# A convolutional attention layer and an eight-expert MLP on one core: tile addresses, PSUM banks, waits, the passage between the stages, and the last image

### What does this kernel compute?

```python
# x: 16 images, 128 channels, 32 x 32 pixels, float32
x = x + conv_attention(ln_over_channels(x))   # qkv 128 -> 768; k = softmax over the pixels
                                              # out = w_out @ (context(k, v) @ q) + b_out
t = tokens(x)                                 # (16, 1024, 128)
n = ln_over_channels(t)
feat = mean(n, axis=0)                        # the mean of all 16 images
w = softmax(feat @ Wr + br)                   # (1024, 8): one weight for a pixel and expert
h = relu(bn1(n @ W1[e] + b1[e]))              # for each of 8 experts
h = relu(bn2(h @ W2[e] + b2[e]))
t = t + sum_e w[:, e] * (h @ Wo[e] + bo[e])
```

### Which lines change?

In the first 15 us TensorE multiplies a constant tile by itself: six times once that tile is set, before it waits for the identity, and five times after the transposes of image 1. A spacer ahead of the second stage's tiles grows by 56 floats a partition, so that they lie 224 bytes higher. Several waits of TensorE go. Ahead of the last image's context, layer work is split into halves and moved between its products; two chunks of the last norm go from GpSimd to ScalarE; one GpSimd subtraction of 128 x 1024 waits for the routing. Experts 0 and 1 are weighed from PSUM, a third routing row is spread by TensorE, and slot 4 is weighed before slot 3. At the end, layer 2 of the last slot goes to another pair of banks, the last subtraction goes to VectorE in two halves, the last bias addition is done five slots from the end, and the last image is added and stored in three pieces.

```diff
-    SPREAD = 2
+    SPREAD = 3
+    LAST_PIECES = [slice(0, BANK), slice(BANK, BANK + 256), slice(BANK + 256, PIXELS)]
+    MIDDLE = 6
-        sb("spacer_experts", [128, 16])
+        sb("spacer_experts", [128, 72])
...
         def _(pe):
-            pe.wait_ge(ident_loaded, 16)
...
+            pe.wait_ge(const_set, 1)
+            keep_running(6)
+            pe.wait_ge(ident_loaded, 16)
             rounds(pe, step)
...
+                if at(t, -1):
+                    keep_running(5)
...
+            def keep_running(count):
+                for _ in range(count):
+                    pe.matmul(p_late[:, 0:128], minus_mean[:], minus_mean[:], start=True, stop=True)
...
                     pe.wait_ge(m_lo_done, t)
-                    if f:
-                        pe.wait_ge(copy2_done, t - 1)
-                    else:
-                        pe.wait_ge(w1_shifted, 1)
...
-                pe.wait_ge(ln_done[1], image + 1)
-                pe.wait_ge(ctx_moved, image + 3 if not isinstance(image, int) else min(image + 3, IMAGES))
-                wait(pe, rows_moved, image)
+                if isinstance(image, int) and image > IMAGES - 4:
+                    pe.wait_ge(ln_done[1], image + 1)
+                    pe.wait_ge(rows_moved, image)
...
-                    pe.wait_ge(copy1_done, IMAGES if at(t, IMAGES - 1) else t + 2)
...
             pe.wait_ge(x1_done, IMAGES - 1)
+            half_layer1(p_k, 1, 0)
             pe.wait_ge(ctx_moved, IMAGES)
...
-            half_layer1(p_k, 1, 0)
+            half_layer1(p_k, 1, 1).then_inc(l1_done, 1)
...
-            half_layer1(p_k, 1, 1).then_inc(l1_done, 1)
+            pe.wait_ge(copy2_done, IMAGES - 1)
+            half_layer2(0)
             pe.wait_ge(m_lo_done, IMAGES)
             add_m(1)
-            layer2(0, 0)
+            half_layer2(1).then_inc(l2_done, 1)
...
+            pe.wait_ge(norm2_middle, 1)
...
             turn(p_k, lambda n: route[:, n, 1:2].to_broadcast([128, 128])).then_inc(spread, 1)
+            pe.wait_ge(z2_moved, EARLY)
+            turn(p_tok, lambda n: route[:, n, 2:3].to_broadcast([128, 128])).then_inc(spread, 1)
...
+            pe.wait_ge(spread_moved[2], 1)
             layer2(4, 4)
...
+                elif at(s, EARLY + 1):
+                    pe.wait_ge(h2w_done, EARLY)
+                elif not at(s, SLOTS - 1):
                     pe.wait_ge(h2w_done, s)
-                layer(z2, 1, k % EXPERTS, h1_hi[k % 2], h1_lo[k % 2], True, True).then_inc(l2_done, 1)
+                layer(z1[(k + 1) % 2] if at(s, SLOTS - 1) else z2, 1, k % EXPERTS, h1_hi[k % 2], h1_lo[k % 2],
+                      True, True).then_inc(l2_done, 1)
...
         # ScalarE
+            for n in range(norm2_split(IMAGES - 1), MIDDLE):
+                ins = nc.scalar.activation(xn2T[:, n, :], xT[:, n, :], ACT.Identity,
+                                           bias=ln[1][:, SHIFT, n:n + 1], scale=ln[1][:, RSTD, n:n + 1])
+            ins.then_inc(norm2_middle, 1)
...
-            act.wait_ge(spread, 1)
-            nc.scalar.copy(route_all[:, 0, :], p_late).then_inc(spread_moved[0], 1)
-            act.wait_ge(spread, 2)
-            nc.scalar.copy(route_all[:, 1, :], p_k).then_inc(spread_moved[1], 1)
             h2_high(0, 0)
+            keep_spread(2, p_tok)
+            keep_spread(0, p_late)
             act.wait_ge(bias_done, 1)
             nc.scalar.copy(bias_out, y).then_inc(bias_moved, 1)
             h2_high(1, 1)
+            keep_spread(1, p_k)
...
         # VectorE
+                if at(s, 0) or at(s, 1):
+                    dve.wait_ge(spread, s + 1)
+                    weights = (p_late, p_k)[s]
...
             weigh(2, 2)
+            weigh(4, 4)
             h1_low(5, 5)
             weigh(3, 3)
-            weigh(4, 4)
...
+            r = (SLOTS - 1) % RING
+            dve.wait_ge(h2_hi_done, SLOTS)
+            for n in range(2):
+                px = slice(BANK * n, BANK * (n + 1))
+                nc.vector.tensor_tensor(h2_lo[r][:, px], h2w[r][:, px], h2_hi[r][:, px].bitcast(F32),
+                                        ALU.subtract).then_inc(last_low_done, 1)
...
         # GpSimd
             shift_xs(1, 1)
+            pool.wait_ge(route_done, 1)
             split_low(1, 1)
...
-                if exists(s - 2):
+                if exists(s - 2) and not at(s, SLOTS + 1):
                     h2_low(s - 2, k - 2)
-                if k % EXPERTS == 7 and exists(s):
+                if k % EXPERTS == 7 and exists(s + EXPERTS):
                     bias_x1(image, k // EXPERTS)
+                if at(s, SLOTS - 5):
+                    bias_x1(IMAGES - 1, 1)
```

More of the change, by code:

```diff
@@ L197, in metaformer_kernel @@
         ln_done = [sem(f"ln_done{k}") for k in range(2)]
+        norm2_middle = sem("norm2_middle")
         norm1_done, norm2_last, feat_done = sem("norm1_done"), sem("norm2_last"), sem("feat_done")
@@ L252, in metaformer_kernel @@
         grown_done, route_done, routeT_done, routeT_moved = sem("grown_done"), sem("route_done"), sem("routeT_done"), sem("routeT_moved")
-        spread, spread_moved = sem("spread"), [sem(f"spread_moved{e}") for e in range(2)]
+        spread, spread_moved = sem("spread"), [sem(f"spread_moved{e}") for e in range(SPREAD)]
         bias_done, bias_moved, feat_most_moved = sem("bias_done"), sem("bias_moved"), sem("feat_most_moved")
@@ L258, in metaformer_kernel @@
         h2w_done, h2_hi_done, h2_lo_done = sem("h2w_done"), sem("h2_hi_done"), sem("h2_lo_done")
-        last_done = sem("last_done")
+        last_done, last_low_done = sem("last_done"), sem("last_low_done")
         xs_hi_done, xs_lo_done, x1_biased, out_done = sem("xs_hi_done"), sem("xs_lo_done"), sem("x1_biased"), sem("out_done")
@@ L365, in _ @@
             sp.wait_ge(out_stored[0], 16 * (IMAGES // 2))
-            for n in range(2):
+            for n, px in enumerate(LAST_PIECES):
                 sp.wait_ge(last_done, n + 1)
-                px = slice(BANK * n, BANK * (n + 1))
-                sp.dma_start(out[IMAGES - 1][:, px], x_res[1][:, px]).then_inc(out_stored[n], 16)
-            sp.wait_ge(out_stored[0], 16 * (IMAGES // 2 + 1))
+                sp.dma_start(out[IMAGES - 1][:, px], x_res[1][:, px]).then_inc(out_stored[n % 2], 16)
+            sp.wait_ge(out_stored[0], 16 * (IMAGES // 2 + 2))
             sp.wait_ge(out_stored[1], 16 * (IMAGES // 2))
@@ L534, in turn_e @@
             def turn_e(t, j, h):
-                if h == 0:
-                    pe.wait_ge(exp_done, 2 * t + j + 1)
-                wait(pe, e_moved, 4 * t + 2 * j + h)
+                if j == h == 0:
+                    pe.wait_ge(exp_done, 2 * t + 1)
+                else:
+                    pe.wait_ge(e_moved, 4 * t + 2 * j + h)
                 for n in range(4):
@@ L572, in half_layer1, with half_layer2 @@
                 return mm
+            def half_layer2(n):
+                px = slice(BANK * n, BANK * (n + 1))
+                for w, part in ((w_hi, h1_hi[0]), (w_lo, h1_hi[0]), (w_hi, h1_lo[0])):
+                    mm = pe.matmul(z2[:, px], w[:, 1, 0, :], part[:, px], start=w is w_hi and part is h1_hi[0],
+                                   stop=part is h1_lo[0], skip_group_check=True)
+                return mm
             def layer1_into(dst, s):
@@ L588, in layer2 @@
                     wait(pe, z2_moved, s)
-                else:
+                elif at(s, EARLY + 1):
+                    pe.wait_ge(h2w_done, EARLY)
+                elif not at(s, SLOTS - 1):
                     pe.wait_ge(h2w_done, s)
-                layer(z2, 1, k % EXPERTS, h1_hi[k % 2], h1_lo[k % 2], True, True).then_inc(l2_done, 1)
+                layer(z1[(k + 1) % 2] if at(s, SLOTS - 1) else z2, 1, k % EXPERTS, h1_hi[k % 2], h1_lo[k % 2],
+                      True, True).then_inc(l2_done, 1)
             def layer3(s, k, image):
                 e, r = (k - L3_LAG) % EXPERTS, (k - L3_LAG) % RING
-                pe.wait_ge(h2_lo_done, s - L3_LAG + 1)
+                if not at(s, SLOTS - 1 + L3_LAG):
+                    pe.wait_ge(h2_lo_done, s - L3_LAG + 1)
                 if isinstance(s, int) and s == L3_LAG:
@@ L604, in layer3 @@
                         px = slice(BANK * n, BANK * (n + 1))
+                        pe.wait_ge(last_low_done, n + 1)
                         for w, part in ((w_hi, h2_hi), (w_lo, h2_hi), (w_hi, h2_lo)):
@@ L631, in _ @@
             mm.then_inc(m_done, 1)
-            half_layer1(p_k, 1, 1).then_inc(l1_done, 1)
+            pe.wait_ge(copy2_done, IMAGES - 1)
+            half_layer2(0)
             pe.wait_ge(m_lo_done, IMAGES)
             add_m(1)
-            pe.wait_ge(copy2_done, IMAGES - 1)
-            layer2(0, 0)
+            half_layer2(1).then_inc(l2_done, 1)
             pe.wait_ge(x1_done, IMAGES)
@@ L795, in z2_out, with keep_spread @@
                 nc.scalar.copy(z2_early[s], z2).then_inc(z2_moved, 1)
+            def keep_spread(e, src):
+                act.wait_ge(spread, e + 1)
```

(35 more changed lines are left out.)

### What did one profiled run look like?

The page is one execution under the profiler, slowest core; times in us unless marked ns, Lnnn a source line. Parts: engine busy times, 40 slices in busy tenths (PEclk is TensorE's granted clock), DMA queues, the critical chain, the costliest instruction groups (busy, mean ns, idle before and its releaser), DMA issues.

```text
span 809.6 us, 12552 instructions
## 1 busy us (share of the span) xinstructions
PE 785.4 (97%) x4082; PEld 652.7 (81%) x4082; DVE 531.2 (66%) x1011; ACT 434.1 (54%) x563; POOL 648.5 (80%) x518
## 2 busy tenths in 40 slices
PE   6999999999998899999999999999999999999997
PEld 4998998999886678888888888888888888888885
DVE  5688787878787556566566665665656656566563
ACT  2575767667665545455454554545545455454542
POOL 5548788887888488888888888888888888888855
PEclk9999999999999999999999999999999999999999
DMA  7124233242521343031130311303213032130100
GB/s 242 54 79 145 92 109 127 78 156 79 209 109 50 116 172 130 1 130 60 71 130 0 130 68 61 130 0 130 80 49 130 0 130 80 49 131 9 44 27 26
DMA packets 22622, 73.09 MB, mean 90 GB/s; under 512 B 2864, under 2 KB 7352, under 8 KB 20544
## 3 DMA queue, kind: packets, MB, share of 16 engines
q1 hardware_dynamic: 22592, 72.71, 25.0%
HBM read 55.76 MB, written 16.94 MB: 90 GB/s over the span
## 4 chain that ended last, share of the span: by engine, by line
PE 65%; DVE 2%; POOL 2%; DMA 1%; issue 0%; ACT 0%; POOLq 0%; SPq 0%; DVEq 0%; ACTq 0%
PE psum L562 63%; DMA route_all<-route_scratch 1%; PE psum L518 0%; POOL xn2T L1151 0%; PE psum L552 0%; POOL h_lo L1175 0%; POOL x_res L1208 0%; POOLq L84 0%; POOL xn_lo L1175 0%; DVE shifted L1068 0%; DVE feat_most L1016 0%; PE psum L660 0%; DVE st L958 0%; DMA route_scratch<-routeT 0%; PE psum L570 0%
## 5 line engine op out<-in xcount | busy, mean ns | idle before, releaser
L1000 DVE SCALAR_TENSOR_TENSOR h_lo<-psum,h_hi 128x1024 fp32r<-128x1024 f32 x128 | 156.7, 1224 | 199.2 <-ACT h_hi L790 199.2
L790 ACT ACTIVATE h_hi<-psum 128x1024 fp32r<-128x1024 f32 x128 | 131.5, 1027 | 249.5 <-PE psum L562 249.3
L1175 POOL TENSOR_TENSOR h_lo<-w_raw,h_hi 128x1024 fp32r<-128x1024 f32 x64 | 155.0, 2423 | 50.1 <-ACT h_hi L802 50.1
L562 PE MATMUL psum<-h_hi,w_hi 128*128 128x512 f32 x384 | 121.7, 398 | 2.2 <-DVE w_raw L1016 1.6
L562 PE MATMUL psum<-h_lo,w_hi 128*128 128x512 f32 x384 | 120.9, 396 | 0.0
L562 PE MATMUL psum<-h_hi,w_lo 128*128 128x512 f32 x384 | 120.0, 393 | 0.0
L1016 DVE SCALAR_TENSOR_TENSOR w_raw<-psum,minus_t,route_all 128x1024 f32<-128x1024 f32 x93 | 118.5, 1274 | 0.0
L1175 POOL TENSOR_TENSOR xn_lo<-feat_most,xn_hi 128x1024 fp32r<-128x1024 f32 x32 | 77.4, 2418 | 38.1 <-ACT xn_hi L802 38.1
L1143 POOL TENSOR_TENSOR ln<-ln,const 128x8 f32<-128x8 f32 x32 | 52.5, 1640 | 53.2 <-DVE ln L984 53.2
L562 PEld LDWEIGHTS psum<-h_hi,w_hi 128*128 128x128 f32 x384 | 71.5, 188 | 21.8 <-issue 3.1
L562 PEld LDWEIGHTS psum<-h_hi,w_lo 128*128 128x128 f32 x384 | 72.1, 188 | 18.0
(11 more groups left out here) (178 smaller groups left out, 1493.9 us busy)
## 6 DMA issues: line engine op xcount, KB each, us to landing
rows<-rows_scratch SPq DMA_DIRECT2D x16, 1024.0 KB, 7.2
route_all<-in_x SPq DMA_DIRECT2D x16, 512.0 KB, 3.8
x_res<-in_x SPq DMA_DIRECT2D x16, 512.0 KB, 3.3
x_scratch<-x_res SPq DMA_DIRECT2D x16, 512.0 KB, 2.8
xs_in<-x_scratch SPq DMA_DIRECT2D x16, 512.0 KB, 4.7
x_res<-x_scratch SPq DMA_DIRECT2D x16, 512.0 KB, 3.3
out<-x_res SPq DMA_DIRECT2D x15, 512.0 KB, 2.6
route_all<-route_scratch SPq DMA_DIRECT2D x6, 512.0 KB, 6.9
```

The lines of the kernel that those rows point to most:

```text
L562: mm = pe.matmul(dst[:, px], w[:, which, e, :], part[:, px], start=first and w is w_hi and part is hi, stop=last and part is lo, skip_grou ...
L790: nc.scalar.activation(h1_hi[r][:], z1[r] if src is None else src, ACT.Relu).then_inc(h1_hi_done, 1)
L1000: nc.vector.scalar_tensor_tensor(out=h1_lo[r][:], in0=z1[r] if src is None else src, scalar=0.0, in1=h1_hi[r][:].bitcast(F32), op0=ALU.max ...
L1175: nc.gpsimd.tensor_tensor(h2_lo[r][:], h2w[r], h2_hi[r][:].bitcast(F32), ALU.subtract).then_inc(h2_lo_done, 1)
```

### How long did it take before?

| | |
|---|---|
| median of three runs | 812.0 us |
| the profiled execution's own time | 811.38 us |
| its span | 809.6 us |
| TensorE matmul busy | 785.4 us, 97% |
| VectorE, ScalarE, GpSimd busy | 531.2, 434.1, 648.5 us |
| TensorE busy, 0 to 20 us | 11.94 us |
| TensorE busy, 245 to 290 us | 38.87 us |
| TensorE busy, 300 to 790 us | 490 us of 490 |
| TensorE busy, 790 us to the end | 13.63 us |
| chain that ended last: expert layers, 285.86 to 793.10 us | 507.24 us |

### Faster or slower?

The kernel now needs 1.8% less time.

The changed kernel takes 797.4 us (median of four runs, 796.39 to 798.06) where the kernel before, run beside it, takes 811.9 us. The ratio is 0.9818, with an interval of 0.9801 to 0.9835. The prediction was 805.2 us with a range of 802.6 to 808.2: the direction is right, the gain of 14.5 us is twice the 6.8 us that were forecast, and the time lies outside the range.

The account below looks back on a forecast made before the run. TensorE was taken to bound the kernel wherever it is fed, never idling from 300 to 790 us; start 0, passage 3.6, end 3.1 and stage one 0.1 sum to 6.8 us, giving 805.2 us, range 802.6 to 808.2.

Parts of the forecast that it names:

- the address shift: Expert layers, tiles 224 bytes higher: accesses 2% slower over 507 us would add 10 us, giving 815 us; slower 0.02.
- The start: First k product waits until 18.47 us behind the expert weights' load and scaling; neither moves, so 0 us.
- The possibility named first: At the start, the constant matmuls may let the first eight transposes run at about 1 us instead of 1.97.
- the other half: At the start, VectorE scales expert weights on their landing at 14.93; the first k product waits behind that until 18.47.
- Stage one: The waits removed in stage one were mostly met already: gain 0.1 us.
- The passage: Between the stages: GpSimd pass held back 1.8 us, norm chunks about 0.4, layer 2 of slot 5 earlier; gain 3.6 us.
- The end: Last slot: layer 2 stops waiting, bias addition leaves GpSimd's queue, last layer 3 starts at about 801.5; gain 3.1 us.

### Why was the prediction half the size: the rate of the matmuls was taken as fixed?

**The main cause.** The forecast was a gain of 6.8 us, to 805.2; measured were 14.5 us, to 797.4. Of the 14.5 us, 8.4 come from one line that only moves tiles: a spacer 56 floats longer, which puts most moving operands of the expert layers 224 bytes higher. (A matmul streams its moving operand, here 128 x 512, past weights that were loaded before it.) With it undone in the changed kernel the time is 805.8 us instead of 797.4; with it alone the kernel before goes from 811.8 us to 803.3. In the traces the stretch of some 2,170 matmuls in which TensorE never idles runs at 232.9 ns a matmul with the old place and at 229.0 ns with the new one, in the kernel before and in the changed one alike.

**The step that failed.** The prediction began with this: from 300 to 790 us TensorE never idles, and the change takes no matmul out of that stretch, so the time can only come from the two ends and the passage between the stages. The first half is true; the conclusion is not. A stretch that is 100% busy still has a rate, and the rate hung on addresses. The prediction did name the address shift, but only as the strongest way to a slower kernel, 2% and 815 us. It was 1.7% in the other direction. Nothing in the profile before gave the sign; with a stretch of 507 us behind it, the shift deserved a term with both signs and a wider range.

**What sets the rate.** With the new spacer in the kernel before, a further shift of all tiles by 192 bytes, weights and all, left 229.0 ns as it was, so there the absolute address did not matter. Shifting the moving operands and the tiles behind them by the same 192 bytes against the weights gave 226.9 ns and 799.4 us. In place of the new spacer, one that moves the tiles by 32 bytes, onto a multiple of 64, gave 232.3 ns and 810.5 us. Inside one execution the rate goes with the operand too: in the kernel before, the matmuls whose moving operand already lay where the new spacer puts the others took 230.3 ns from start to start, the others 233.3. This points to the place of the moving operand relative to the weights, and the best of the places tried is the one where both begin at the same address modulo 512 bytes. No run moved the weights alone, so a part played by other tiles that stayed with them is not excluded. But in the kernel before with the new spacer alone the intervals between 300 and 775 us fall into three values, 225 to 226, 229 to 230 and 231 to 232 ns, a third of them in each. A fixed pattern of this kind would not be expected from the changing accesses of other engines; that is an argument and not a test. The law and its period are open: four relations are measured, not a curve. The Trainium skill (SBUF — State Buffer, "Who interferes with whom") gives TensorE two read ports, one for the moving operand and one for the weights, and calls them independent. Taken to mean that neither read ever holds up the other, this does not agree with the case: with the same instructions the interval goes from 232.9 to 226.9 ns by where the tiles lie. The measurement decides.

**The start, forecast at 0.** Right in its effect. The matmuls of the constant tile gained nothing: without them the changed kernel takes 796.65 us beside 797.41, within the spread of either. The possibility named first did not come, that they would let the first eight transposes run in about 1 us: these took 1.97 us with them as without. What mattered was the other half: the first k product waits for work behind the load of the expert weights, which lands at about 15 us in either kernel. That the load always hides TensorE's pace here is not so: in one execution without the constant matmuls (the one that gave 226.9 ns a matmul) sixteen transposes took 3.68 us instead of 1.96, ScalarE's copy then waited 0.75 us for TensorE, and the k product came 4.1 us after VectorE's start on the loaded weights instead of 3.5.

**Stage one, forecast at 0.1.** This step was too small: it gave 1.1 us between the first k product and the last context product. The transpose that turns the norm's rows had 0.7 us of idle time ahead of it in ten images, put down to no releaser, and has none without its three waits. This suggests that waits that are already met cost together some 70 ns in front of a short instruction. No run took only the waits away, so this is read from traces, not isolated; but the gain is there in the changed kernel with the old tile places as well (18.57 to 244.03 us), and not in the kernel before with the new places (18.83 to 245.38, as long as the 18.47 to 245.11 of before).

**The passage, forecast at 3.6.** It gave 2.0 us. The step said that holding back a GpSimd pass frees the softmax's small subtraction, that the routing, with two chunks of norm moved to ScalarE, comes some 2.2 us earlier, and that layer 2 of slot 5 starts 3.6 us earlier. The mechanism at its head was right: the subtraction went from 2.05 us to 0.23, and the routing came at 267.1 us where 268.2 was forecast, stage one having ended about 1.0 us ahead. The Trainium skill (SBUF — State Buffer, "Who interferes with whom") says that a VectorE instruction with two inputs in SBUF contends with a GpSimd instruction that reads SBUF; this trace agrees, 2.05 us beside such a pass and 0.23 without it. Two things went otherwise behind that. TensorE's slow stretch did not vanish with the idle time ahead of the transposes that turn the routing, it came earlier: the granted clock was 0.50, the lower of its two levels, from 266 to 268 us, after a wait of 0.46 us and the logits' products of eight columns. So layer 2 of slot 3 took 1.05 us for two matmuls that take 0.63 at the full clock, and the turns began at 267.90 us, 0.8 behind the routing; from there they took 0.12 us each (3.90 us for 32), near the 0.11 forecast. Before, the stretch of 0.50 lay at 272 to 274 us, in the turns, behind 2.16 us of idle time. Windows of the kernel before (busy us and count of TensorE, its weight loads, VectorE, ScalarE, GpSimd; granted clock; DMA):

```profile
266.00:268.00 2.00, 2.00 (x15) 1.82 (x15) 0.98 (x3) 0.99 (x2) 0.93 (x1) 1.00 0.00 0
...
272.00:274.00 2.00, 2.00 (x11) 2.00 (x10) 0.00 (x0) 1.00 (x1) 0.00 (x0) 0.50 0.00 0
```

and after:

```profile
266.00:268.00 2.00, 2.00 (x6) 1.31 (x6) 1.61 (x5) 0.51 (x2) 0.80 (x1) 0.50 0.02 4
...
272.00:274.00 2.00, 2.00 (x6) 0.71 (x6) 1.10 (x2) 2.00 (x3) 1.40 (x1) 1.00 0.30 123
```

And the gain was partly given back one slot later. Layer 2 of slot 5 started at 280.61 us, 5.3 us earlier than before (285.86) and better than the 282.2 forecast. But slot 3 is now weighed last, until 282.55; ScalarE's copy of that result stands in its program ahead of slot 6's relu, which so runs only at 283.54, and VectorE's weighing of slot 5, at 285.73, follows both. Layer 2 of slot 6 waits 2.26 us for it and keeps 3.0 us of the lead, 2.0 of them from the passage. So the sum failed in that it stopped at slot 5.

**The end, forecast at 3.1.** It gave 2.9 us, as the rows show it by the mechanism that was named, though no run took these edits apart: layer 2 of the last slot into other banks, the bias addition out of GpSimd's queue, the last subtraction on VectorE. The last layer 3 waits for nothing where it waited 0.68 us after a GpSimd queue of three passes.

So the parts that were argued from waits came to 6.8 us forecast and 6.0 measured: the changed kernel with the old tile places took 805.8 us where the kernel before took 811.8. That their sum came so close is partly luck, as stage one gave 1.0 us more than forecast and the passage 1.6 less.

### What carries over to other kernels?

A stretch in which TensorE is always busy is bounded by the rate of its matmuls, and that rate can move, here by 0.3 to 2.6%, with where the moving operands lie relative to the weights: measure the start-to-start interval, and try a spacer of a few dozen floats before any reordering. When a diff moves tiles, give that a term of its own with both signs, however small the edit looks. When work is brought forward, add up one slot further than the one that was freed, along each engine's own program order.

### What did the runs show of the hardware?

- The interval between the 128 x 512 matmuls of the expert layers, with a weight load before each, was 232.9, 232.3, 229.0 or 226.9 ns, set by spacers alone; over 2,178 matmuls the extremes lie 13 us apart (507.24 and 494.10 us). With the moving operands and the weights at one place modulo 512, the unchanged program gains 12.5 us from spacers alone (811.9 to 799.4). Whether that place adds to the changed kernel was not tried.
- The other engines' instructions of the layers hardly changed from before to after: VectorE's subtraction from PSUM took 1224 ns on average in both, ScalarE's relu 1027 and 1026, GpSimd's subtraction 2423 and 2410.
- Small matmuls ahead of the data, six before the first transposes, left eight transposes at 1.97 us, where eight at 14.82 us took 1.10. For a later group of sixteen transposes the traces differ: 1.91 us in both executions with eleven such matmuls, 1.96 in three executions without them and 2.89 to 3.68 in three others.
- TensorE's granted clock fell to 0.50 at about 265 us, after 2.0 us of matmuls of eight output columns, in which the trace shows it busy, and an idle time of 0.46 us ahead of them.
